# Shared expert whole ahead of the experts, seven row buffers, VectorE's routing in pieces, casts in other places

**Profile.** How to read it: one execution, slowest core, us unless ns; L and a number is a source line. 1 busy time by engine, 2 the same in 40 slices (tenths; PEclk the granted TensorE clock), 3 DMA queues, 4 the chain that set the end, 5 groups by cost and what they waited for, 6 DMA issues and landing times.

```text
span 2254.9 us, 28453 instructions; the slowest of 8 cores (2188.1 to 2254.9 us)
## 1 busy us (share of the span) xinstructions
PE 1858.2 (82%) x9404; PEld 869.5 (39%) x9404; DVE 931.2 (41%) x1430; ACT 469.1 (21%) x737; POOL 334.2 (15%) x402
## 2 busy tenths in 40 slices
PE   2696759999999899999999477778888786877894
PEld 2342324444444444444444233334444343433341
DVE  3352325555542255555325932222222222215646
ACT  3521102222211222222113112222222222200000
POOL 0200001000000000000001112222222222213323
PEclk9798879999999999999999788889899898888997
DMA  7968875688844288887338964656545556497547
GB/s 185 184 105 156 157 164 103 114 123 123 121 107 130 66 120 121 123 123 112 94 112 133 111 193 160 208 203 207 172 164 175 184 164 209 148 216 229 172 166 251
DMA packets 94445, 344.31 MB, mean 153 GB/s; under 512 B 19360, under 2 KB 19616, under 8 KB 85472
## 3 DMA queue, kind: packets, MB, share of 16 engines
q0 software_dynamic: 52112, 235.31, 52.6%
q1 hardware_dynamic: 42192, 107.18, 13.6%
HBM read 577.41 MB, written 123.21 MB: 311 GB/s over the span
## 4 chain that ended last, share of the span: by engine, by line
PE 60%; DMA 24%; DVE 9%; issue 4%; ACT 2%; POOL 1%; DVEq 0%; SPq 0%; ACTq 0%; POOLq 0%
PE PS L995 19%; DMA XR<-xnd,IDX 11%; PE PS L1071 10%; PE PS L1199 9%; DMA x1p<-XS 5%; PE PS L1234 5%; DVE XT L1691 3%; PE PS L1011 2%; PE PS L997 2%; PE PS L1004 2%; DMA WS<-ws 2%; DMA XT<-x1d 2%; PE PS L1180 2%; PE PS L1192 2%; PE PS L887 2%
## 5 line engine op out<-in xcount | busy, mean ns | idle before, releaser
L995 PE MATMUL PS<-XNT,STR 128*128 128x512 bf16 x2048 | 487.4, 381 | 3.2 <-DVE XAALL L1386 2.6
L1199 PE MATMUL PS<-EW,XRT 128*128 128x512 bf16 x1264 | 325.1, 404 | 11.1 <-DMA EW<-wcat,WIX 9.8
L995 PEld LDWEIGHTS PS<-XNT,STR 128*128 128x128 bf16 x2048 | 197.7, 98 | 234.8 <-issue 12.3
L1435 DVE TENSOR_TENSOR AR<-PS,SR 128x512 bf16<-128x512 f32 x256 | 176.1, 688 | 246.0 <-ACT SR L814 232.9
L814 ACT ACTIVATE SR<-PS 128x512 bf16<-128x512 f32 x256 | 139.5, 595 | 530.6 <-PE PS L997 522.8
L1545 DVE TENSOR_TENSOR EA<-PS,ES 128x512 bf16<-128x512 f32 x79 | 54.6, 692 | 455.4 <-PE PS L1199 455.4
L1071 PE MATMUL PS<-WD,ACTT 128*128 128x512 bf16 x1024 | 230.6, 384 | 0.2 <-issue 0.2
L1199 PEld LDWEIGHTS PS<-EW,XRT 128*128 128x128 bf16 x1264 | 126.8, 103 | 157.9 <-issue 39.9
L1192 PE MATMUL PS<-identb_s,XR 128*128 128x128 bf16 x632 | 54.6, 237 | 131.8 <-DMA XR<-xnd,IDX 131.8
L1234 PE MATMUL PS<-EW,EAT 128*128 128x512 bf16 x632 | 151.9, 384 | 1.0 <-ACT EAT L798 1.0
L512 POOL DMA_INDIRECT EW<-wcat,WIX x79 | 79.2, 1003 | 458.1 <-PE PS L1234 423.8
(11 more groups left out here) (211 smaller groups left out, 1910.4 us busy)
## 6 DMA issues: line engine op xcount, KB each, us to landing
wcat<-w POOLq DMA_DIRECT2D x48, 1024.0 KB, 15.7
ysd<-YB SPq DMA_DIRECT2D x158, 256.0 KB
STR<-st POOLq DMA_DIRECT2D x64, 608.0 KB, 9.0
XS<-x SPq DMA_DIRECT2D x32, 512.0 KB, 10.8
WD<-wd POOLq DMA_DIRECT2D x16, 512.0 KB, 10.9
x1p<-XS SPq DMA_DIRECT2D x16, 512.0 KB, 9.7
XST<-x1p SPq DMA_DIRECT2D x16, 512.0 KB, 3.6
x1d<-XST SPq DMA_DIRECT2D x16, 512.0 KB, 3.1
```

Source lines behind the costliest of these rows:

```text
L995: pe.matmul(bank[:, :], lhsT=w[:, k * 1024 + dc * 128:k * 1024 + (dc + 1) * 128], rhs=XNT[:, dc, tok], start=dc == 0, stop=False)
L1199: m = pe.matmul(PS[bank][:, :], lhsT=XRT[p % 2][:, dc, :], rhs=w[:, lo + dc * 512:lo + (dc + 1) * 512], start=dc == 0, stop=dc == 7)
L1435: vec.tensor_tensor(AR[n % 4][:, :], PS[2 + i % 2][:, :], SR[n % 3][:, :], OP.mult).then_inc(*a_ready.inc(n))
```

**Starting point.**

| what | us |
|---|---|
| median of three runs | 2247.64 (2241.97 to 2248.87) |
| the profiled execution: time | 2256.43 |
| its span, slowest core (core 1) | 2254.9 |
| spans of the eight cores | 2188.1 to 2254.9 |
| TensorE busy | 1858.2 (82%) |
| VectorE busy | 931.2 (41%) |
| shares of the last chain | PE 60%, DMA 24%, DVE 9% |
| of these, XR<-xnd,IDX | 11% |
| experts: 1331.74 (first transposes) to about 1976 | 645 |
| behind them, to the end | 279 |

**Reference program.**

```python
xn = layernorm(x)
# a scan over time
x_b = einsum('btd,ed->bte', xn, b_w) + b_b
h = scan(lam * h + (1.0 - lam) * xt)
attn = einsum('btd,ed->bte', h_all, c_w) + c_b
# experts: 16, the best 4 of each token, INTER = 512
weights, indices = _gate(xt, gate_w)
h1 = einsum('td,edi->tei', xt, w1)
h3 = einsum('td,edi->tei', xt, w3)
y = einsum('tei,eid,te->td', silu(h1) * h3, w2, c)
# the shared expert, SHARED_INTER = 1024
z = silu(xt @ ws1) * (xt @ ws3) @ ws2
x = x + attn + y + z
```

**Patch.** All four quarters of the shared expert run behind xb and ahead of the experts; the results of three lie in the columns of XNT whose tokens are done. The matrix product that inverts the places and VectorE's rest of the routing and its last four scans go between the shared expert's pieces. There are seven row buffers, four output buffers and twelve YG buffers. Casts are moved from the attention's output into the feed-forward and the down-projection.

```diff
-        SHA = [at(f"SHA{i}", o, [128, 8, 512]) for i, o in enumerate(
-            (O_STR, O_XNT + 48 * KB, O_XNT + 72 * KB, O_XNT + 96 * KB))]
+        SHA0 = at("SHA0", O_STR, [128, 8, 512])
+
+        SHA = [SHA0[:, :, :]] + [XNT[:, :, 512 * i:512 * i + 512] for i in range(3)]
...
-        XR = [at(f"XR{i}", OB + 2 * KB * i, [128, D]) for i in range(2)]
-        XRT = [at(f"XRT{i}", OB + (4 + 2 * i) * KB, [128, 8, 128]) for i in range(2)]
-        ES = [at(f"ES{i}", OB + (8 + i) * KB, [128, 512]) for i in range(2)]
-        EA = [at(f"EA{i}", OB + (10 + i) * KB, [128, 512]) for i in range(2)]
-        EAT = [at(f"EAT{i}", OB + (12 + i) * KB, [128, 4, 128]) for i in range(2)]
-        YB = [at(f"YB{i}", O_STR + (38 + 2 * i) * KB, [128, 512], F32) for i in range(3)]
-
-        WS3B = at("WS3B", O_WD, [128, 8, 1024])
-        CW = at("CW", O_WD + 24 * KB, [128, 8, 1024])
-        WS2 = at("WS2", O_WD + 48 * KB, [128, 8, 1024])
-        NYG = 7
-        YG = [at(f"YG{i}", (O_WD + (72 + 4 * i) * KB) if i < 6 else OB, [128, D], F32) for i in range(NYG)]
-        XT = [at(f"XT{i}", OB + (4 + 4 * i) * KB, [128, D], F32) for i in range(2)]
-        CB = at("CB", O_STR + 38 * KB, [128, D], F32)
-        S2R = [at(f"SP{i}", O_STR + (42 + i) * KB, [128, 512]) for i in range(3)]
+        NXR = 7
+        XR = [at(f"XR{i}", OB + 2 * KB * i, [128, D]) for i in range(NXR)]
+        XRT = [at(f"XRT{i}", OB + (14 + 2 * i) * KB, [128, 8, 128]) for i in range(2)]
+        YB = [at(f"YB{i}", OB + (18 + 2 * i) * KB, [128, 512], F32) for i in range(4)]
+        ES = [at(f"ES{i}", OB + (26 + i) * KB, [128, 512]) for i in range(2)]
+        EA = [at(f"EA{i}", OB + (28 + i) * KB, [128, 512]) for i in range(2)]
+        EAT = [at(f"EAT{i}", OB + (30 + i) * KB, [128, 4, 128]) for i in range(2)]
+
+        CW = at("CW", O_WD + 72 * KB, [128, 8, 1024])
+        WS2 = at("WS2", O_WD, [128, 8, 1024])
+        NYG = 12
+        YG = [at(f"YG{i}", O_WD + (24 + 4 * i) * KB, [128, D], F32) for i in range(NYG)]
+        XT = [at(f"XT{i}", OB + 4 * KB * i, [128, D], F32) for i in range(2)]
+        CB = at("CB", OB + 8 * KB, [128, D], F32)
...
-            sync.wait_ge(*ea_ready.val(NP - 1))
-            sync.wait_ge(*at_ready.val(NP - 1))
+                    sync.dma_start(out=ysd[b * 128:(b + 1) * 128, dh * 512:(dh + 1) * 512], in_=YB[n % 4][:, :]
+                                   ).then_inc(*y_out[n % 4].inc(n, 16))
+            sync.wait_ge(*rt_full.val(NP - 1))
             for i in range(2):
                 sync.dma_start(out=XT[i][:, :], in_=x1d[i * 128:(i + 1) * 128, :]
                                ).then_inc(*xt_in[i].inc(i, 16))
-            for n in range(2 * NP - 3, 2 * NP):
-                sync.wait_ge(*y_out[n % 3].val(n))
...
-        CAST_AT = list(range(12, NFC, 2)) + list(range(NFC + 3, 2 * NFC, 2))
+        CAST_AT = [n for n in list(range(12, NFC)) + list(range(NFC + 3, 2 * NFC)) if n % 5 in (0, 2, 4)]
...
-            for n in (0, 4, 7):
+            for n in (4,):
...
-            for n in (8, 12, 15, 16):
+            for n in (12, 16):
...
-            for n in (20, 23, 24, 28):
+            for n in (20, 24):
...
-                            for t in (1, 4):
+                            for t in (0, 2, 4, 6):
...
-            for t in (3, 6):
+            for t in (1, 3, 5, 7):
...
-                pool.indirect_dma_start(out=XR[p % 2][:, :], out_offset=None, in_=xnd,
+                pool.indirect_dma_start(out=XR[p % NXR][:, :], out_offset=None, in_=xnd,
                                         in_offset=bass.IndirectOffsetOnAxis(ap=IDX[:, b:b + 1], axis=0)
-                                        ).then_inc(*xr_in[p % 2].inc(p, 16))
-
-
-            pool.wait_ge(*g1_v.val("wix"))
-            pool.wait_ge(*wcat_out.val(0))
+                                        ).then_inc(*xr_in[p % NXR].inc(p, 16))
+
+
             pool.wait_ge(*inv_full.val(0))
             pool.wait_ge(*g1_v.val("idx"))
             pool.wait_ge(*xb_full.val(31))
             for i in range(2):
                 pool.wait_ge(*xn_out[i].val(14 + i))
-                load_rows(i)
+            for p in range(NXR):
+                load_rows(p)
+            pool.wait_ge(*g1_v.val("wix"))
+            pool.wait_ge(*wcat_out.val(0))
             load_expert(pool, 0, 0)
-            pool.wait_ge(*sa_ready.val(7))
-            pool.wait_ge(*ss_ready.val(7))
             load_expert(pool, 1, 0)
             pool.wait_ge(*h_ready.val(7))
-            pool.wait_ge(*s3_full.val((0, 7)))
+            load_expert(pool, 3, 0)
+            pool.wait_ge(*s3_full.val((3, 7)))
             load_expert(pool, 2, 0)
-            load_expert(pool, 3, 0)
             for p in range(NP):
-                if p + 2 < NP:
+                if p + NXR < NP:
                     pool.wait_ge(*rt_full.val(p))
-                    load_rows(p + 2)
+                    load_rows(p + NXR)
                 if 1 <= p and p + 3 < NP:
                     pool.wait_ge(*ey_full.val(2 * (p - 1) + 1))
                     load_expert(pool, (p + 3) % NS, (p + 3) // NS)
 
-            for s, nm, dst in ((3, "", None), (0, "ws3", WS3B), (1, "cw", CW), (2, "ws2", WS2)):
-                if dst is not None:
-                    last = max(p for p in range(NP) if p % NS == s)
-                    pool.wait_ge(*ey_full.val(2 * last + 1))
-                    load_w(pool, nm, dst, 8192, 2048, "ws3b" if nm == "ws3" else nm)
-
-            for n in range(2 * NP - 3, 2 * NP):
-                pool.wait_ge(*y_out[n % 3].val(n))
+            pool.wait_ge(*ey_full.val(2 * (NP - 4) + 1))
+            load_w(pool, "cw", CW, 8192, 2048)
+            pool.wait_ge(*ey_full.val(2 * (NP - 3) + 1))
+            load_w(pool, "ws2", WS2, 8192, 2048)
+
+            for n in range(2 * NP - 4, 2 * NP):
+                pool.wait_ge(*y_out[n % 4].val(n))
             pool.wait_ge(*ey_full.val(2 * NP - 1))
-            pool.wait_ge(*rt_full.val(NP - 1))
...
+            pe.wait_ge(*w_in["ws1"].val(0))
+            pe.wait_ge(*w_in["ws3"].val(0))
+            for n in range(27, 32):
+                pe.wait_ge(*v_ready.val(XB_ORDER[n]))
+            for tb in range(NTB):
+                shared(pe, tb)
+            experts(pe)
+            pe.wait_ge(*w_in["cw"].val(0))
+            pe.wait_ge(*w_in["ws2"].val(0))
+            for n in range(32):
+                out1(pe, n)
+
+        def token_of_rows(pe):
 
             pe.wait_ge(*g1_v.val("r1"))
             pe.wait_ge(*b1_ready.val(0))
...
                     m = pe.matmul(PS[7][:, 0:NB], lhsT=R1[:, k, i, :], rhs=B1[:, k, i, :],
                                   start=k + i == 0, stop=k == 3 and i == NT - 1)
             m.then_inc(*inv_full.inc(0))
-            pe.wait_ge(*w_in["ws1"].val(0))
-            pe.wait_ge(*w_in["ws3"].val(0))
-            for n in range(27, 32):
-                pe.wait_ge(*v_ready.val(XB_ORDER[n]))
-            shared(pe, 0, WS3)
-            experts(pe)
-            pe.wait_ge(*w_in["ws3b"].val(0))
-            shared(pe, 1, WS3B)
-            pe.wait_ge(*w_in["cw"].val(0))
-            pe.wait_ge(*w_in["ws2"].val(0))
-            for tb in range(NTB):
-                pe.wait_ge(*sa_ready.val(8 * tb + 7))
-                for n in range(8 * tb, 8 * tb + 8):
-                    out1(pe, n)
-                if tb + 2 < NTB:
-                    shared(pe, tb + 2, WS3B)
-
-        def shared(pe, tb, w3):
+
+        def shared(pe, tb):
             for ic in range(8):
                 n = 8 * tb + ic
-                if n == 8:
-                    pe.wait_ge(*rt_ready.val(NP - 1))
-                    pe.wait_ge(*es_ready.val(NP - 1))
-                    pe.wait_ge(*ea_ready.val(NP - 1))
+                if n == 5:
+                    token_of_rows(pe)
                 if n >= 2:
                     pe.wait_ge(*ss_ready.val(n - 2))
                 for dc in range(8):
                 if n >= 2:
                     pe.wait_ge(*sa_ready.val(n - 2))
                 for dc in range(8):
-                    m = pe.matmul(PS[2 + ic % 2][:, :], lhsT=w3[:, dc, ic * 128:(ic + 1) * 128],
+                    m = pe.matmul(PS[2 + ic % 2][:, :], lhsT=WS3[:, dc, ic * 128:(ic + 1) * 128],
                                   rhs=XNT[:, dc, tb * 512:(tb + 1) * 512], start=dc == 0, stop=dc == 7)
                 m.then_inc(*s3_full.inc((tb, ic)))
 
...
-            scan1(vec, 0)
-            scan1(vec, 1)
+            for ec in range(4):
+                scan1(vec, ec)
             places(vec)
-            for ec in range(2, 6):
-                scan1(vec, ec)
-            vec.wait_ge(*inv_full.val(0))
-            vec.wait_ge(*xn_out[1].val(15))
-            vec.tensor_copy(IDX[:, :], PS[7][:, 0:NB]).then_inc(*g1_v.inc("idx"))
-            for ec in range(6, 8):
-                scan1(vec, ec)
-            shared_vector(vec, 0)
+            for tb in range(NTB):
+                shared_vector(vec, tb)
             for p in range(NP + 1):
...
```

(77 more changed lines are left out.)

**Effect.** The edit saved 6.9% of the run time.

The changed kernel takes 2090.56 us (median of four runs, 2081.36 to 2093.81), the kernel before 2244.80 us (2238.64 to 2248.87) beside it. The ratio is 0.931 with a 95% interval of 0.927 to 0.935, 154 us less. The prediction was 2096 us, with a range of 2060 to 2140 us.

The account below looks back on a forecast made before the run. Three waits bound the kernel behind 1235 us; 62 us (experts' start) - 140 us (experts) - 79 us (tail) = -157 us, from 2248 to 2091 us. With some added for colliding transfers: 2096 us, range 2060 to 2140 us.

Parts of the forecast that it names:

- Rows behind weights: In the experts, two row buffers make row gathers wait behind weight loads (116.6 us idle); seven give 41 us.
- What the weights still cost: In the experts, weight loads landing in up to 16 us, asked three blocks (17.5 us) ahead, cost 43 us.
- TensorE's clock: In the experts, TensorE runs slow after stalls: eight products then take 3.3 us, not 1.73.
- The start of the experts: First expert block at 1393 us against 1332 us before, 62 us later, with the shared expert ahead of it.
- The end: Tail behind the experts: 200 us for 279 us, 79 us less, paced by two tile buffers.
- Before 1235 us: Up to about 1235 us the change moves only casts; nothing was expected there.

**Why the prediction was right.**

The time was forecast at 2096 us and measured at 2090.6 us, 154 us under the kernel before. The main cause of the gain is the lead of seven row buffers: a gather of a block's rows no longer holds up TensorE when it is issued right behind a gather of expert weights. With two row buffers alone put back, the changed kernel took 2194.2 us, 104 us more. The second cause, which the forecast had at nothing, is that casts left the end of the attention: with the casts alone put back it took 2129.7 us, 39 us more. That the sum came within 6 us is partly luck: these 40 us or so made up for as much promised too much elsewhere.

**Rows behind weights: right.** The forecast was that two buffers let a row gather wait behind a weight gather, and that seven give it enough lead. With two buffers the lead was 5.7 us from issue to use, since GpSimd issues the row gather behind the one of weights. Five more buffers make it 35 us by the length of a block (an estimate), not the 41 us forecast, and that was enough. In the kernel before TensorE waited 20 times for rows in the experts, 131.8 us on the slowest core; in the changed kernel it never did. The same waits also vanish from the kernel before, with its two buffers, when the weights aren't gathered anew: its expert stage then took 492.5 us in place of 637 (later blocks then go through the slot's first expert). The Trainium skill, "DMA: Bandwidth & Descriptors", section "Two DMAs through the same engine are not ordered", says that descriptors of one queue of a DMA engine start in order; the traces fit it: with two buffers put back, a row gather that was issued 1.3 us behind one of weights landed 13.6 us after its issue, where the median was 5.1 us. They do not show it alone, since the engines were 0.93 busy while TensorE waited for these rows, and a smaller share of full engines would make the gather late too.

**What the weights still cost: right in kind, wrong in the lead.** The forecast for the experts was 79 blocks of 5.85 us, 462 us, and 43 us for weight gathers that land in up to 16 us and are asked for three blocks (17.5 us) ahead. The stage took 522 us, 60 us over the 462. Without new weights it took 466.5 us, so nearly all of the 60 is theirs: 34 to 49 us of idle time over the cores, and slow products behind it. The step that failed is the lead: a gather is wanted 10.9 us after its issue, not 17.5, because TensorE runs a block's first layer ahead of the second layer of the block before, and so frees a slot one block later. A gather that landed after 12.2 us was waited for 1.6 us, which a lead of 17.5 us would have covered. Gathers in pairs make it worse, as was foreseen: of two that were issued 5.85 us apart the second landed after 20.8 us, with the DMA engines 0.98 to 1.00 busy at 289 to 413 GB/s behind its issue, where a block without them takes 0.43.

**TensorE's clock: right.** The forecast had eight products behind a stall take 3.3 us in the chain, not 1.73. In the changed kernel, after a wait of 3.0 us, eight took 3.57 us in the timeline, not 1.89, and behind a stall of 7.2 us before 3.54. The granted clock in these two stretches was 0.52 of full speed, and 1.00 in the blocks that follow: its two levels, 1.2 and 2.4 GHz. From 1350 to 1850 us the mean granted clock was 0.89 of full speed before and 0.96 after. The Trainium skill, "TensorE: Matmul & The Clock Gate", section "What's actually happening", has idling as what closes the gate and work as what opens it; the rows agree. So a wait for data costs more than its idle time: without new weights the kernel before idled about 15 us for rows in the experts in place of 124 (median core), 109 us less, and the stage was 144.5 us shorter.

**The start of the experts: right.** The forecast was 62 us more for this stage, for three quarters of the shared expert (83 us of products) moved ahead of the experts, less the time that TensorE no longer waits for VectorE. Measured 60 us. With VectorE's routing put back between the scans, TensorE idled 30.1 us again in the products before the scan and the experts began 23 us later.

**The end: right in kind, 15 us too much.** The forecast was 200 us for this stage, measured 203. The gain was taken from the slowest core, 279 us before, where the median core had 267.5; so the gain is 64 us, not 79. With the three parts of the shared expert gone, the stage advances two tiles in 22 to 26 us. The trace reads as paced by two tile buffers (store, load and sums of one tile follow each other in its chain), which no run tested. It gained nothing from more gather buffers: with seven in place of twelve the kernel took 2087.8 us. It starts with 22.7 us of TensorE waiting for ws2, whose load is issued only when the third block from the end is done.

**Before 1235 us: wrong.** "The change moves only casts, and I expect nothing there": the feed-forward began 43 us earlier. The step that failed is that the moved casts were put at nothing, and no reason was given. The trace of before had it in sight: from 120 to 330 us TensorE was busy 146 of 210 us, and 53% of the slowest core's chain there was stores of x1p. Eleven casts ran in that stretch, then five, and the median store landed in 6.2 us, not 9.7. With the old casts put back the feed-forward began at 322 us again, in place of 281. In the feed-forward, where they went, nothing got longer (871.5 and 873 us). The stores are issued by SyncE and the casts by GpSimd, on different queues; the Trainium skill, "DMA: Bandwidth & Descriptors", section "Issuing engines are not separate DMA queues", says that DMAs of both run on the same engines and interleave; the trace agrees, since casts of one queue lengthened the stores of the other.

**Why the sum still came out.** The errors cancel: -43 us not foreseen, against 25 us and 15 us promised too much in the experts and at the end. Of these 40 us, 20 are levels that were forecast too low (505 for 522 us, 200 for 203 us). The other 20 come from reading the slowest core: its experts took 645 us before where the median core had 637, and its end 279 us where the median had 267.5. Over the cores the expert stage took 602 to 648 us before, and 489 to 493 us without new weights, so it is the weight gathers that tell the cores apart; afterwards it took 515 to 528 us. On the core that was slowest before, the stages gave 49, 1, -59, 127 and 75 us, 193 us in all. The metric got 154: the core that was fastest before (2188 us), and so had least to win, gained 108 us and is the slowest in the profile after.

What stays open: the size of the part of VectorE's order, between 23 and 36 us; 15 of the 115 us gained in the experts; and whether the order in the queue or the full DMA engines made the row gathers late. No run moved the shared expert alone. By the table it costs 60 us ahead of the experts and the end is 64 us shorter, so by itself it would bring about 4 us (an estimate from these two rows); its use is the space. In the kernel before WS1, the weights of the shared expert's first layer, is still needed behind the experts, and the scratch of the experts with seven row buffers reaches over the place of WS1. Two other orders weren't tried either: rows issued ahead of the weights, and a block's second layer ahead of the next block's first.

**What to carry to other kernels.**

Where small gathers and large ones share an issuing queue, choose the small one's lead by the large one's landing time, not its own: here a median of 3.4 us where no new weights were gathered, 13.6 us behind 3 MB of weights, with a block every 5.85 us. And read the lead from the trace, from issue to use: the number of buffers promised three blocks for the weights and two for the rows, and it was 10.9 and 5.7 us. Place background casts in stretches where the chain is TensorE's, not where it runs through stores: here the feed-forward took them for 1.5 us. And when the change is to waits that differ between cores, forecast each core: the gain of the core that was slowest is an upper bound, here 193 us for 154, and another core sets the end.

**What the runs showed of the hardware.**

- Eight cores together: the gathers of 3 MB of weights that TensorE waited for landed in 12.2 to 20.8 us in the chain of the changed kernel. The DMA engines' busy share was only 0.63 from 1350 to 1850 us, but 0.98 and 1.00 in the two blocks behind the issue of the slowest of them and 0.43 in a block without weights: a mean share well under one hid stretches in which the engines were full.
- With rows and stores but no new weights, a DMA share of 0.42 (1350 to 1800 us) went with an expert stage of 466.5 us, 4.5 us over its bare products.
- Six casts of 1 MB (source 2 MB) fewer in 200 us made the 512 KB stores of another queue land in 6.2 us in place of 9.7, and the stage 43 us shorter.
- The granted clock was 0.52 of full speed in the 3.6 us behind an idle time of 3.0 us, and 1.00 again in the next 6 us: a stall of 3.0 us cost TensorE about 4.7 us (3.57 us for products that take 1.89 otherwise).
